# Ternary weights in four VectorE passes, with the last sum formed by TensorE

### What does this kernel compute?

```python
def ternary_quant(w_fp32, g=64):
    w = w_fp32.astype(jnp.bfloat16)
    w_g = w.reshape(-1, g)
    scale = jnp.clip(jnp.mean(jnp.abs(w_g), axis=-1, keepdims=True), 1e-08, None)
    q = jnp.clip(jnp.round(w_g / scale), -1, 1)
    w_hat = (q * scale).reshape(w.shape)
    return w + jax.lax.stop_gradient(w_hat - w)
...
gu = jnp.einsum('bsd,hd->bsh', x, ternary_quant(w_gate_up))
gate, up = jnp.split(gu, 2, axis=-1)
h = jax.nn.silu(gate) * up
hn = rms_norm(h)
return jnp.einsum('bsh,dh->bsd', hn, ternary_quant(w_proj))
```

### What was edited?

The threshold is no longer computed by an operation of its own: one operation scales the group's mean and compares it with |w|. The last sum, w + (w_hat - w), is no longer formed by VectorE: TensorE multiplies both bf16 terms with the identity and adds them in f32 PSUM, so a turning job is four blocks of two matmuls in place of eight transposes, and there are twelve jobs in place of six. All six w pieces keep a place of their own. Each piece is turned singly, in six units in place of three. The tables of steps, of gate and up products, and of the splits are set anew: the high part of a split and the low part now have tables of their own.

```diff
-            jobs += [("wt", 2 * TURN_UNITS.index(s) + k) for k in range(2)]
+            jobs += [("wt", 2 * TURN_UNITS.index(s) + half) for half in range(2)]
...
-FFN_FIRST = [0, 0, 0, 2, 1, 1, 2, 2, 2, 1, 1, 1, 1, 2, 0, 0]
-PREPARED = {1: 2, 3: 3, 6: 4, 8: 5}
-TERN_STEPS = (2, 2, 2, 2, 2, 3, 3, 2, 2, 2, 3, 3, 2, 0, 0, 0)
+FFN_FIRST = [0, 0, 0, 0, 1, 1, 2, 2, 1, 1, 2, 2, 2, 2, 0, 0]
+PREPARED = {1: 2, 4: 3, 6: 4, 9: 5}
+TERN_STEPS = (2, 2, 2, 2, 2, 2, 2, 2, 2, 2, 2, 2, 1, 0, 0, 0)
...
-    return [(1 + k // 6, k % 6) for k in range(first, first + TERN_STEPS[s])]
-SPLIT_AT = {13: ((0, 0),), 14: ((0, 1), (1, 0)), 15: ((1, 1),)}
-TURN_UNITS = (2, 7, 12)
+    return [(1 + k // 5, k % 5) for k in range(first, first + TERN_STEPS[s])]
+SPLIT_HIGH = {11: (0, 0), 13: (0, 1), 14: (1, 0), 15: (1, 1)}
+SPLIT_LOW = {12: (0, 0), 14: (0, 1), 15: (1, 0), 16: (1, 1)}
+TURN_UNITS = (1, 3, 5, 8, 10, 13)
...
-        tern_w, tern_a, tern_s = (
-            [w1_flat[:, (3 * k + n) * PIECE:(3 * k + n + 1) * PIECE] for k in range(2)] for n in range(3))
-        tern_q = w0_flat
+        tern_w = [w0_flat[:, n * PIECE:(n + 1) * PIECE] for n in (0, 2, 4, 1, 3, 5)]
+        tern_s, tern_a, tern_d = (
+            [w1_flat[:, (2 * n + k) * PIECE:(2 * n + k + 1) * PIECE] for k in range(2)] for n in range(3))
...
 def turned_weights (ScalarE)
-                src = misc(0, ("wt", k))[:, :].bitcast(BF16)
-                if n < NGU:
-                    dst = wguT[:, :, n * 512:(n + 1) * 512]
+                src = misc(0, ("wt", k))[:, :]
+                if i < NGU:
+                    dst = wguT[:, half, i * 512:(i + 1) * 512]
...
                 nc.scalar.activation(dst, src, ACT.Copy).then_inc(wt_freed.sem, 1)
...
 def turn_weights (TensorE)
-                pe.wait_ge(tern_ready, 2 * (k // 2) + 2)
-                misc_take(pe, 0, ("wt", k))
...
-                    mm = nc.tensor.transpose(dst[:, j * P:(j + 1) * P], tern_q[:, at_:at_ + P], identb[:, :])
+                pe.wait_ge(tern_ready, n + 1)
+                misc_take(pe, 0, name)
+                for j in range(4):
+                    at_ = j * DIM + half * P if i < NGU else (4 * half + j) * P
+                    dst = misc(0, name)[:, j * P:(j + 1) * P]
+                    nc.tensor.matmul(dst, tern_w[n][:, at_:at_ + P], identb[:, :], start=True, stop=False)
+                    mm = nc.tensor.matmul(dst, tern_d[n % 2][:, at_:at_ + P], identb[:, :], start=False, stop=True)
...
 def scales (VectorE)
-                nc.vector.tensor_scalar(tthr[i], tscl[i], 257.0 / 512.0, None, ALU.mult).then_inc(tern_scaled, 1)
-                dve.wait_ge(tern_scaled, 3 * n + 3)
...
 def quantise (VectorE)
-                    op = nc.vector.tensor_tensor(grouped(a), grouped(a), spread(tthr[i]), ALU.is_gt)
+                    nc.vector.scalar_tensor_tensor(out=grouped(a), in0=spread(tscl[i]), scalar=257.0 / 512.0,
+                                                   in1=grouped(a), op0=ALU.mult, op1=ALU.is_lt).then_inc(tern_step, 1)
...
-                    op = nc.vector.tensor_tensor(a, a, w, ALU.subtract)
-                else:
-                    op = nc.vector.tensor_tensor(tern_q[:, i * PIECE:(i + 1) * PIECE], w, a, ALU.add)
+                    if n >= 2:
+                        misc_wait(dve, 0, ("wt", 2 * (n - 2) + 1))
+                    nc.vector.tensor_tensor(tern_d[n % 2], a, w, ALU.subtract).then_inc(tern_ready, 1)
```

More of the change, by code:

```diff
@@ L264, in build @@
         tern_raw = [raw_room[TERN_ORDER.index(i)] for i in range(NPIECE)]
-        tern_w, tern_a, tern_s = (
-            [w1_flat[:, (3 * k + n) * PIECE:(3 * k + n + 1) * PIECE] for k in range(2)] for n in range(3))
-        tern_q = w0_flat
+        tern_w = [w0_flat[:, n * PIECE:(n + 1) * PIECE] for n in (0, 2, 4, 1, 3, 5)]
+        tern_s, tern_a, tern_d = (
+            [w1_flat[:, (2 * n + k) * PIECE:(2 * n + k + 1) * PIECE] for k in range(2)] for n in range(3))
         small = H[:, HC - 1, :]
         tsum = [small[:, 0 + 40 * i:0 + 40 * i + PG] for i in range(NPIECE)]
-        tthr = [small[:, 16 + 40 * i:16 + 40 * i + PG] for i in range(NPIECE)]
         tscl = [small[:, 32 + 40 * i:32 + 40 * i + PG // 2].bitcast(BF16) for i in range(NPIECE)]
@@ L381, in build @@
         y_ready = sig("y_ready", 2)
-        wt_freed = sig("wt_freed", 6)
+        wt_freed = sig("wt_freed", 2 * NPIECE)
         tern_act = sem("tern_act")
@@ L434, in tiles @@
             return ap.rearrange("p (n q) -> p n q", q=QT) if i else ap
-        TURNS = [0, 2, 1, 3, 4, 5]
         def grouped(ap):
@@ L691, in prepare, with turned_weights @@
                     act.wait_ge(tern_ready, n - 1)
-                nc.scalar.activation(tern_w[k], tern_raw[i], ACT.Copy).then_inc(tern_act, 1)
+                nc.scalar.activation(tern_w[n], tern_raw[i], ACT.Copy).then_inc(tern_act, 1)
                 act.wait_ge(tern_act, 3 * n + 1)
-                nc.scalar.activation(tern_a[k], tern_w[k], ACT.Abs).then_inc(tern_act, 1)
-                nc.scalar.activation(tern_s[k], tern_w[k], ACT.Sign).then_inc(tern_act, 1)
+                nc.scalar.activation(tern_a[k], tern_w[n], ACT.Abs).then_inc(tern_act, 1)
+                nc.scalar.activation(tern_s[k], tern_w[n], ACT.Sign).then_inc(tern_act, 1)
             prepare(0)
-            def turned_weights(k):
-                n = TURNS[k]
+            def turned_weights(n, half):
+                i, k = TERN_ORDER[n], 2 * n + half
                 misc_wait(act, 0, ("wt", k))
-                src = misc(0, ("wt", k))[:, :].bitcast(BF16)
-                if n < NGU:
-                    dst = wguT[:, :, n * 512:(n + 1) * 512]
-                    src = src.rearrange("p (c n) -> p c n", c=DC)
-                else:
-                    j = 2 * (n - NGU)
-                    dst = wpT[:, 2 * j:2 * j + 4, :]
+                src = misc(0, ("wt", k))[:, :]
+                if i < NGU:
+                    dst = wguT[:, half, i * 512:(i + 1) * 512]
+                else:
+                    dst = wpT[:, 4 * half:4 * half + 4, (i - NGU) * P:(i - NGU + 1) * P]
                     src = src.rearrange("p (c n) -> p c n", c=4)
@@ L824, in _ @@
                         first_blocks(b, s - 1)
-                    for k in range(2) if b == 0 and s in TURN_UNITS else ():
-                        turned_weights(2 * TURN_UNITS.index(s) + k)
+                    for half in range(2) if b == 0 and s in TURN_UNITS else ():
+                        turned_weights(TURN_UNITS.index(s), half)
                     if s == OT_UNIT:
@@ L830, in _ @@
                         prepare(PREPARED[s])
-                    for n, k in SPLIT_AT.get(s, ()) if b == 0 else ():
-                        split_ffn1(n, k)
+                    if b == 0 and s in SPLIT_HIGH:
+                        split_ffn1(*SPLIT_HIGH[s])
                 turned_outputs(b, 1)
@@ L889, in _, with turn_weights @@
             pe.wait_ge(ident_loaded, 16)
-            def turn_weights(k):
-                n = TURNS[k]
-                pe.wait_ge(tern_ready, 2 * (k // 2) + 2)
-                misc_take(pe, 0, ("wt", k))
[L896 to L899, removed]
-                    else:
-                        at_ = 2 * HID * DIM // P + (j % 2) * HID + (4 * (n - NGU) + j // 2) * P
-                    mm = nc.tensor.transpose(dst[:, j * P:(j + 1) * P], tern_q[:, at_:at_ + P], identb[:, :])
-                misc_done(mm, ("wt", k))
+            def turn_weights(n, half):
+                i, name = TERN_ORDER[n], ("wt", 2 * n + half)
+                pe.wait_ge(tern_ready, n + 1)
[5 more added lines that the diff above has]
+                    mm = nc.tensor.matmul(dst, tern_d[n % 2][:, at_:at_ + P], identb[:, :], start=False, stop=True)
+                misc_done(mm, name)
             def turn_rows(b):
@@ L1035, in projected @@
                     if b == 0 and t == 0:
-                        pe.wait_ge(wt_freed.sem, wt_freed.at(0, 6))
+                        pe.wait_ge(wt_freed.sem, wt_freed.at(0, 2 * NPIECE))
                     if first == 0:
@@ L1055, in _ @@
                             if b == 0 and i % 4 == 0 and kind == "gate":
-                                pe.wait_ge(wt_freed.sem, wt_freed.at(0, 2 * (i // 4) + 2))
+                                pe.wait_ge(wt_freed.sem, wt_freed.at(0, 4 * (i // 4) + 4))
                             ffn_job(kind, i)
@@ L1063, in _ @@
                         attend0(b, s - 2)
-                    for k in range(2) if b == 0 and s in TURN_UNITS else ():
-                        turn_weights(2 * TURN_UNITS.index(s) + k)
+                    for half in range(2) if b == 0 and s in TURN_UNITS else ():
+                        turn_weights(TURN_UNITS.index(s), half)
                 pe.wait_ge(sq_ready.sem, sq_ready.at(b, 1))
@@ L1318, in scales @@
                 nc.vector.tensor_reduce(tsum[i], grouped(tern_a[n % 2]), AX.X, ALU.add).then_inc(tern_scaled, 1)
-                dve.wait_ge(tern_scaled, 3 * n + 1)
```

(31 more changed lines are left out.)

### Where does the old version spend its time?

How to read it: one execution, slowest core, us unless ns; L and a number is a source line. 1 busy time by engine, 2 the same in 40 slices (tenths; PEclk the granted TensorE clock), 3 DMA queues, 4 the chain that set the end, 5 groups by cost and what they waited for, 6 DMA issues and landing times.

```text
span 827.5 us, 13259 instructions
## 1 busy us (share of the span) xinstructions
PE 774.2 (94%) x4608; PEld 478.4 (58%) x4608; DVE 613.6 (74%) x1644; ACT 474.1 (57%) x962; POOL 295.0 (36%) x255
## 2 busy tenths in 40 slices
PE   4877968989999999999999999999999999999996
PEld 2554656836436667856446667865545667774533
DVE  6969786778857677787957677787976667778862
ACT  3796755253786766133795765243686766233483
POOL 1258651032006886001104887101102988200201
PEclk9989889999999999999999999999999999999998
DMA  9131002076003120039001310028101310007400
GB/s 301 54 91 45 1 27 82 1 202 181 3 2 97 46 59 8 1 109 242 9 2 46 84 59 20 1 78 252 30 2 32 85 33 1 2 36 231 91 3 26
DMA packets 56819, 55.37 MB, mean 67 GB/s; under 512 B 14257, under 2 KB 43313, under 8 KB 56753
## 3 DMA queue, kind: packets, MB, share of 16 engines
q1 hardware_dynamic: 52768, 49.63, 21.0%
q10 hardware_dynamic: 3664, 3.84, 1.7%
q0 software_dynamic: 320, 1.05, 0.4%
HBM read 39.00 MB, written 15.24 MB: 66 GB/s over the span
## 4 chain that ended last, share of the span: by engine, by line
PE 69%; DVE 11%; issue 11%; ACT 5%; POOL 2%; DMA 1%; ACTq 0%; POOLq 0%; DVEq 0%
PE bank L929 13%; PE bank L1040 6%; PE bank L1247 5%; PE bank L1231 5%; PE bank L964 5%; PE bank L1142 5%; PE bank L1026 5%; PE bank L1170 4%; PE bank L1214 3%; PE bank L1007 3%; PE bank L975 2%; PE bank L1219 2%; PE bank L1162 2%; PE bank L989 2%; ACT region L764 1%
## 5 line engine op out<-in xcount | busy, mean ns | idle before, releaser
L1605 DVE TENSOR_REDUCE mx<-bank 128x1 f32<-128x512 f32 x256 | 161.2, 686 | 27.6 <-PE bank L1170 22.7
L605 POOL TENSOR_TENSOR region<-region 128x512 f32<-128x512 f32 x75 | 99.9, 1332 | 148.1 <-DVE region L1423 143.4
L929 PE MATMUL bank<-xnT,wrope 128*128 128x512 f32 x320 | 147.4, 603 | 2.6 <-ACT xnT L734 1.6
L879 ACT ACTIVATE region<-bank 128x512 f32<-128x512 f32 x256 | 132.9, 602 | 25.7 <-PE bank L1219 24.2
L764 ACT ACTIVATE region<-region,nb 128x128 f32<-128x128 f32 x256 | 81.5, 390 | 69.3 <-DVE nb L1435 69.2
L929 PEld LDWEIGHTS bank<-xnT,wrope 128*128 128x128 f32 x320 | 58.7, 194 | 64.9 <-issue 60.3
L601 POOL TENSOR_TENSOR region<-region,sin_sb 128x512 f32<-128x512 f32 x60 | 79.8, 1330 | 42.6 <-ACT region L747 42.0
L634 POOL TENSOR_TENSOR region<-region,bo_bc 128x256 f32<-128x256 f32 x16 | 11.6, 728 | 204.0 <-DVE region L1484 204.0
L1416 DVE TENSOR_TENSOR region<-bank,cos_sb 128x512 f32<-128x512 f32 x80 | 54.3, 686 | 34.1 <-PE bank L929 33.8
L964 PE MATMUL bank<-region 128*128 128x128 f32 x512 | 76.1, 295 | 3.3 <-POOL region L605 1.7
L745 ACT ACTIVATE region<-bank 64x512 f32<-64x512 f32 x80 | 47.5, 594 | 49.0 <-DVE region L1416 39.6
(11 more groups left out here) (144 smaller groups left out, 1341.0 us busy)
## 6 DMA issues: line engine op xcount, KB each, us to landing
wrope<-in_wrope SPq DMA_DIRECT2D x80, 128.0 KB, 2.2
scratch<-region SPq DMA_DIRECT2D x16, 512.0 KB, 5.0
Qp<-scratch SPq DMA_DIRECT2D x56, 128.0 KB, 3.6
Kp<-scratch SPq DMA_DIRECT2D x56, 128.0 KB, 3.7
scratch<-region SPq DMA_DIRECT2D x16, 256.0 KB, 5.8
X<-in_x SPq DMA_DIRECT2D x4, 512.0 KB, 4.1
out<-X SPq DMA_DIRECT2D x16, 128.0 KB, 1.9
VW<-v_rows SPq DMA_DIRECT2D x16, 102.0 KB, 2.7
```

The source lines that it names most:

```text
L605: nc.gpsimd.tensor_tensor(dst, dst, tiles(sw[:, r % 2, :], i), ALU.add)\
L879: nc.scalar.activation(P1[:, n % 8, :], turned_bank(n)[:, :], ACT.Exp, scale=SCALE1)\
L929: mm = nc.tensor.matmul(misc(b, name)[:, 0:width], lhs(c), xnT[:, c, :], start=(c == 0), stop=(c == DC - 1))
L1605: nc.vector.tensor_reduce(mx1[:, g % 2, column:column + 1], scores_bank(m)[:, :], AX.X, ALU.max)\
```

### How long did it take before?

| | |
|---|---|
| time, median of 3 runs | 830.34 us (828.94 to 831.46) |
| profiled execution, its own time | 829.26 us |
| its span | 827.5 us |
| TensorE matmul busy | 774.2 us (94%) |
| VectorE busy | 613.6 us (74%) |
| ScalarE busy | 474.1 us (57%) |
| GpSimd busy | 295.0 us (36%) |

### What happened to the run time?

Run time went down by 1.1%.

The kernel after takes 821.07 us (median of 4 runs, 819.88 to 823.13) against 830.26 us of the kernel before on the same chip: ratio 0.9893, 95% interval 0.9877 to 0.9908, or some 8.9 us less by the ratio.

The account below looks back on a forecast made before the run. The prediction took VectorE to carry the chain of waits for most of 63 to 120 us in the first row's loop. Its terms, -8.4 - 2 + 3 = -7.4 us, gave 823 us, range 816 to 829.

Parts of the forecast that it names:

- The passes: First row's loop: six last sums (7.0 us) and six threshold scalings (3.2 us) leave VectorE, 8.4 us of it inside the loop.
- The splits: Each high and low part spread over two units returns about 2 us of the waits near 126 to 139 us.
- The additions: First row's loop: TensorE some 5.7 us more for matmuls, ScalarE 1.7 us more for evictions; 3 us taken as exposed.
- The waits that should go: TensorE's 7.5 us before the old transposes for a pair's last pass; same chain as VectorE's work, not added again.
- The rotating banks: Rival: TensorE and three rotating banks become the limit, 7.4 us of added work exposed, about 835 us; slower 0.08.
- It carries to the end: The gain of 7.4 us falls early, in the first row; later rows run unchanged, so it lasts to the end.

### Why was the prediction right?

The prediction was 823 us, some 7 us less than before, from three terms: 8.4 us of VectorE work taken out of the first row's loop, 2 us from splits spread over two units, 3 us given back by added TensorE and ScalarE work. Measured: 821.07 us, 8.9 us less. The 8.4 us were reckoned as five sixths of the two removed operations' 10.2 us, which is 8.5; in the trace 9.3 us of them stood in the loop, since the first piece's, ahead of it, were short (0.69 and 0.17 us).

**Main cause.** VectorE sat on the chain of waits in the first batch row's loop, with 41 of the 57 us from 63 to 120 us in the trace before, and the change took work off it there. With only the old split table put back into the changed kernel the ratio to before is still 0.9909, 7.6 us of the 8.9. With VectorE's two removed operations put back as well the gain is gone (831.41 us, ratio 1.0003, interval 0.9988 to 1.0019). No engine waits there for the sum that was put back, so it is VectorE's time that counts. And the removal acts where the prediction had it: with the old splits, the profiled loop's way to the scores of unit 12 (of 16, counted from 0) falls from 86.4 to 81.3 us with it.

**The passes, predicted 8.4 us.** Held where the splits stay old: 7.8 us (plus or minus 2.1), with 7.5 us less VectorE busy time in the traces. With the splits moved they add 3.1 us (plus or minus 2.4). So their worth depends on what else is on the path.

**The splits, predicted 2 us.** They add 1.3 us (plus or minus 2.1) on top of the removed passes, but give 6.0 us when the passes are all there, and 4.3 us as the only change to the kernel before. The prediction called them a small addition; they are a second cause that could have bought much of the gain by itself. Passes and splits overlap by 4.7 us (13.8 against 9.1), with an uncertainty of 3.1 us. Both shorten the way to the second projection behind the loop, but in the traces not in one place: the removed passes act mainly ahead of unit 12, the moved splits behind it (24.9 to 22.5 us with the passes there, 24.7 to 20.9 without). By which wait the overlap arises isn't shown, and single traces are too coarse for it: TensorE's wait for the value windows alone, in an early unit that the split tables do not touch, was 2.6 us with the old split table put back and 5.1 us in the changed kernel.

**The additions, predicted 3 us exposed: the mis-sized term.** All that is neither pass nor split (twice the turning matmuls, twelve evictions, single turns a unit later, another table of gate and up products) costs 0.2 us, interval -1.0 to +1.6. That is a balance, not proof that the additions are free: with passes and splits both put back, the profiled loop reaches unit 12 3.6 us later than before and is 4.3 us shorter behind it. What gives these 4.3 us isn't separated; the last turn handles one piece in place of two, and in the old kernel with the new splits the product table also made the part ahead 1.9 us longer and the part behind 1.8 us shorter.

Part of the term was too dear for a reason that the traces show. Its price was read at a granted clock of 0.50, where sixteen transposes take 1.68 us from the first start to the next work's start (1.89 us to the modelled end of the last), and sixteen of the new matmuls take 1.68 us too; at 1.00 eight take 0.44 us. First of before, then of after:

```profile
84.14 1.89 PE L902 MATMUL bank<-identb,w0T 128*128 128x128 bf16 x16 [0.65 <-DVE w0T L1339]
85.82 0.74 PE L964 MATMUL bank<-region 128*128 128x128 f32 x2
...
84.10:86.00 1.90, 1.86 (x17) 1.86 (x18) 1.27 (x2) 0.79 (x1) 0.45 (x1) 0.50 0.00 0
```

```profile
53.15 0.29 PE L895 MATMUL bank<-identb,w0T 128*128 128x128 bf16 x1
...
54.83 0.53 PE L958 MATMUL bank<-region 128*128 128x128 f32 x1
...
123.85 0.22 PE L895 MATMUL bank<-identb,w0T 128*128 128x128 bf16 x1 [2.19 <-DVE th L1438]
...
124.29 1.11 PE L958 MATMUL bank<-region 128*128 128x128 f32 x8
...
53.10:54.90 1.80, 1.80 (x21) 1.76 (x17) 0.00 (x0) 0.60 (x1) 0.00 (x0) 0.50 0.01 2
...
123.80:124.30 0.50, 0.45 (x9) 0.48 (x9) 0.50 (x1) 0.08 (x1) 0.00 (x0) 1.00 0.00 0
```

(In the lines with a colon the columns are the stretch, its length, busy time of TensorE, weight load, VectorE, ScalarE and GpSimd, and the granted clock. 0.50 and 1.00 are the levels of 1.2 and 2.4 GHz.) Nine of the twelve blocks of eight ran at 1.00, so by these figures all 96 matmuls take an estimated 6.4 us against 5.0 for the 48 transposes: 1.4 us more, not 5.7. ScalarE's evictions went from 5.8 to 6.8 us, 1.0 more and not 1.7.

**The waits that should go.** TensorE's 7.5 us in front of the transposes for VectorE's last pass did go. In their place stand 9.5 us in front of the same turns for a free PSUM bank. The rotating banks, named as the way to the slower side, do bind, but no cost beyond that of the old waits shows: with passes and splits both put back these waits were 11.3 us and the time that of before. What the changed kernel would gain without them no run shows. A wait of 5.1 us for the value windows' load came too; with that load issued earlier it vanished, and the time went from 821.07 to 821.05 us, ratio 0.9878 against 0.9893 with overlapping intervals.

**It carries to the end.** The prediction had the later rows run unchanged. From the second projection of the first row to the end the traces have 686.1 us before and 686.8 after.

### What carries over to other kernels?

Where one engine's program order carries the chain, work taken from it there can count almost in full (7.5 us of busy time gave 7.8, plus or minus 2.1) until the next thing on the path takes over; two such cuts on one path need not add, so measure each with the other absent and present. A wait that disappears from one engine's list may come back under another name in front of the same instruction; only a run with the rest put back tells whether it costs anything. And a price read from a row holds at the clock of that row: look at the granted clock of its stretch first.

### What did the runs show of the hardware?

A plain pass of 128x1024 bf16 with two SBUF operands took 0.68 us while GpSimd stood idle, and 1.66 us beside a GpSimd product. Both lines are the sign product of the kernel before (start us, us), and GpSimd's two lines follow (it is idle from 56.88 to 61.38 us):

```profile
59.15 0.68 DVE L1333 TENSOR_TENSOR w1T<-w1T 128x1024 bf16<-128x1024 bf16 x1
...
114.30 1.66 DVE L1333 TENSOR_TENSOR w1T<-w1T 128x1024 bf16<-128x1024 bf16 x1
```

```profile
61.38 1.27 POOL L601 TENSOR_TENSOR region<-region,sin_sb 128x512 f32<-128x512 f32 x1 [4.50 <-ACT region L747]
...
113.27 2.15 POOL L618 TENSOR_TENSOR region<-region 128x512 f32<-128x512 f32 x1
```

So the mean of a VectorE group is a mixture, and moves when a change shifts which passes meet GpSimd: the sign product went from 913 to 1254 ns that way (its six passes took 0.69 to 1.68 us), and with the difference pass took back 3.8 us of the 10.2 removed; the product with the scale took back another 1.4, and the compare gave 1.1. The Trainium skill says the same in "SBUF — State Buffer", section Who interferes with whom: a VectorE instruction with two SBUF inputs contends with a GpSimd instruction that reads SBUF, and the order of issue decides which of the two blocks. The trace agrees, with 0.68 us alone against 1.66 us for the pass begun behind GpSimd's product, and that product took 2.15 us instead of 1.27: it had itself begun while VectorE's compare ran (112.55 to 114.27 us).

The fused scale and compare took 1.22 us where it began ahead of GpSimd's product, which then was the one to wait (2.20 us instead of 1.27); first VectorE's line, then GpSimd's, of the kernel after:

```profile
69.28 1.22 DVE L1323 SCALAR_TENSOR_TENSOR w1T<-H,w1T 128x1024 bf16<-128x1024 bf16 x1
```

```profile
69.44 2.20 POOL L599 TENSOR_TENSOR region<-region,sin_sb 128x512 f32<-128x512 f32 x1 [1.67 <-ACT region L743]
```

The old compare took 1.21 us while GpSimd stood idle (at 75.18 us of the trace before). Its broadcast operand was the f32 threshold, where the fused operation's is the bf16 mean; the product with the scale, which broadcasts that same bf16 mean, took 1.22 us with GpSimd idle (at 59.86 us of the trace before). So no price of the scaling inside the fused operation shows.
